# Edge counts in ranges of 250 columns, with the local tiles made again for each pass

## What was changed

The code columns are cut into 50 ranges of 250, two to a PSUM bank, each with a first chunk and a number of passes of its own; a pass has 8 chunks. VectorE makes each pass's local tiles and code tiles into one of two places (the place is the half of the bank), so no local tile is kept, and ScalarE makes none. Bounds of two ranges are packed into one word, which each engine loads at the start of a bank; the counter of passes done is now kept in registers, not computed beforehand. Stores go from four buffers in place of three, and the last step of the normalisation moves from window 15 to window 17.

```diff
-STRIDE = 15
-PART = 5
+STRIDE = 8
 W = 500
+HALF = W // 2
+HALVES = 2 * WINDOWS
...
-        self.code_hot = sb("code_hot", [P, STRIDE, W], BF16)
+        self.code_hot = sb("code_hot", [P, 2, STRIDE, HALF], BF16)
+        self.local_hot = sb("local_hot", [P, 2, STRIDE, WIDE], BF16)
...
-        self.local_hot = sb("local_hot", [P, CHUNKS + PAD, WIDE], BF16)
...
         @block.vector
         def _(v):
-            for k in range(0, FRONT, FRONT_PART):
-                to = m.local_hot[:, k:k + FRONT_PART, :].rearrange("p n (c x) -> p n c x", x=2)
-                nc.vector.tensor_tensor(to, pairs(m.near[:], FRONT_PART, WIDE), ...
-            loaded = load_bounds(v)
+            done = None
             for w in range(WINDOWS):
-                first, end, made = bounds(v, loaded[w])
+                both = load_bounds(v, w)
                 v.wait_ge(numbered, w + 1)
...
+                for h in range(2):
+                    first, passes = bounds(v, both, h)
+                    with v.Fori(0, passes, 1) as p:
+                        chunk = v.snap(first + p * STRIDE).with_bounds(min_val=0, max_val=CHUNKS - 1)
+
+                        v.wait_ge(used, upto(done, p) + ((p + 63) >> 6))
+                        to = m.local_hot[:, h].rearrange("p n (c x) -> p n c x", x=2)
+                        nc.vector.tensor_tensor(to, pairs(m.near[:], STRIDE, WIDE),
+                                                m.lpair[:, bass.ds(chunk, STRIDE), :].unsqueeze(2).to_broadcast([P, STRIDE, WIDE // 2, 2]),
+                                                ALU.is_equal)
+                        to = m.code_hot[:, h].rearrange("p n (c x) -> p n c x", x=2)
+                        nc.vector.tensor_tensor(to, pairs(m.wide[:, w % 3, HALF * h:HALF * h + HALF], STRIDE, HALF),
+                                                m.gpair[:, bass.ds(chunk, STRIDE), :].unsqueeze(2).to_broadcast([P, STRIDE, HALF // 2, 2]),
+                                                ALU.is_equal).then_inc(hot, 1)
+                    done = past(v, done, passes)
...
         @block.tensor
...
+            pe.sem_inc(used, 2)
...
+                both = load_bounds(pe, w)
...
+                for h in range(2):
+                    _, passes = bounds(pe, both, h)
+                    with pe.Fori(0, passes, 1) as p:
+                        pe.wait_ge(hot, upto(done, p))
+                        for j in range(STRIDE):
+                            ins = nc.tensor.matmul(c.ps[0:P, w % 8, HALF * h:HALF * h + HALF], m.local_hot[:, h, j, 0:P],
+                                                   m.code_hot[:, h, j, :], start=False, stop=False)
+                        ins.then_inc(used, 1)
+                    done = past(pe, done, passes)
...
         @block.scalar
         def _(act):
-            groups = list(range(FRONT, CHUNKS, SHARE))
...
-                for j in range(SHARE):
-                    nc.scalar.activation(square[:, j, :], m.near[:, 0:P], ACT.Square, scale=-1.0, bias=m.lcol[:, k + j:k + j + 1]).then_inc(squared, 1)
```

More of the change, by code:

```diff
@@ L37 @@
 CHUNKS = SUPERS * SUB
-STRIDE = 15
-PART = 5
+STRIDE = 8
 PAD = STRIDE - 1
-FRONT = 234
-FRONT_PART = 26
-SHARE = 4
 WIDE = P + 1
 W = 500
+HALF = W // 2
 WINDOWS = N * T // W
+HALVES = 2 * WINDOWS
 COLS = [(0, 418), (418, 416), (834, 416)]
@@ L97, in __init__ @@
             self.f = early.enter_context(nc.sbuf_tensor("codes", [SUPERS, 4, SUB * P], F32))
-            self.marks = early.enter_context(nc.sbuf_tensor("marks", [SUPERS, 3, WINDOWS], F32))
-            self.meets = early.enter_context(nc.sbuf_tensor("meets", [SUPERS, 2, SUB, WINDOWS], F32))
-            self.line = early.enter_context(nc.sbuf_tensor("line", [1, 6, WINDOWS], F32))
-        self.code_hot = sb("code_hot", [P, STRIDE, W], BF16)
+            self.marks = early.enter_context(nc.sbuf_tensor("marks", [SUPERS, 3, HALVES], F32))
+            self.meets = early.enter_context(nc.sbuf_tensor("meets", [SUPERS, 2, SUB, HALVES], F32))
+            self.line = early.enter_context(nc.sbuf_tensor("line", [1, 3, HALVES], F32))
+        self.code_hot = sb("code_hot", [P, 2, STRIDE, HALF], BF16)
+        self.local_hot = sb("local_hot", [P, 2, STRIDE, WIDE], BF16)
+        sb("past_early", [P, 1024], F32)
         self.gpair = sb("gpair", [P, CHUNKS + PAD, 2], I16)
-        self.lpair = sb("lpair", [P, CHUNKS, 2], I16)
-        self.lcol = sb("lcol", [P, CHUNKS], F32)
+        self.lpair = sb("lpair", [P, CHUNKS + PAD, 2], I16)
         self.near = sb("near", [P, WIDE], I16)
         self.wide = sb("wide", [P, 3, W], I16)
-        self.local_hot = sb("local_hot", [P, CHUNKS + PAD, WIDE], BF16)
-        self.counts = sb("counts", [P, 3, T, W // T], F32)
-        self.square = sb("square", [P, 2, SHARE, P], BF16)
-        self.zeros = sb("zeros", [P, P], BF16)
+        self.counts = sb("counts", [P, 4, T, W // T], F32)
+        self.zeros = sb("zeros", [P, W], BF16)
         self.few = sb("few", [128, 18], F32)
@@ L120, in stage_codes @@
     least, most, number, up, down = (m.few[0:SUPERS, SUB * k:SUB * k + SUB] for k in range(5))
-    wbase = m.marks[:, 0, :].unsqueeze(1).to_broadcast([SUPERS, SUB, WINDOWS])
+    wbase = m.marks[:, 0, :].unsqueeze(1).to_broadcast([SUPERS, SUB, HALVES])
     meets, side = (m.meets[:, k] for k in range(2))
     marks = m.marks[:, 1:3, :].rearrange("p a w -> p (a w)")
[L124 to L128, removed]
+    ends = m.few[0:2 * HALVES, 15:16]
+    wide = lambda x: x.unsqueeze(2).to_broadcast([SUPERS, SUB, HALVES])
+    last, first, rows = (m.line[:, k, :] for k in range(3))
+    loaded_x, loaded_e, const, iota, step, turned, maxed = map(c.semaphore, (
+        "loaded_x", "loaded_e", "const", "iota", "step", "turned", "maxed"))
     LOCAL, CODE = 2 + 2 + 1, 2 + 2 + 2
@@ L143, in _ @@
             nc.gpsimd.memset(c.ones[:], 1.0).then_inc(const, 1)
-            nc.gpsimd.iota(m.marks[:, 0, :], [[W, WINDOWS]], base=0, channel_multiplier=0,
+            nc.gpsimd.iota(m.marks[:, 0, :], [[HALF, HALVES]], base=0, channel_multiplier=0,
                            allow_small_or_imprecise_dtypes=True).then_inc(const, 1)
@@ L154, in _ @@
             nc.gpsimd.memset(m.gpair[:, CHUNKS:, :], -1).then_inc(iota, 1)
[L155 to L161, removed]
+            nc.gpsimd.memset(m.lpair[:, CHUNKS:, :], -1).then_inc(iota, 1)
         @block.vector
@@ L177, in _ @@
             v.wait_ge(const, 5)
-            link(nc.vector.tensor_scalar(least, least, float(1 - W), None, ALU.add))
+            link(nc.vector.tensor_scalar(least, least, float(1 - HALF), None, ALU.add))
             link(nc.vector.tensor_scalar(up, number, 1.0, None, ALU.add))
@@ L185, in _ @@
             link(nc.vector.tensor_tensor(side, meets, wide(up), ALU.mult))
-            link(nc.vector.tensor_reduce(marks[:, 0:WINDOWS], side.rearrange("p j w -> p w j"), AX.X, ALU.max))
+            link(nc.vector.tensor_reduce(marks[:, 0:HALVES], side.rearrange("p j w -> p w j"), AX.X, ALU.max))
             link(nc.vector.tensor_tensor(side, meets, wide(down), ALU.mult))
-            link(nc.vector.tensor_reduce(marks[:, WINDOWS:], side.rearrange("p j w -> p w j"), AX.X, ALU.max))
+            link(nc.vector.tensor_reduce(marks[:, HALVES:], side.rearrange("p j w -> p w j"), AX.X, ALU.max))
             v.wait_ge(turned, 6)
-            for k in (3, 4, 5, 0, 1, 2):
-                if k < 3:
-                    v.wait_ge(locals_out, k + 1)
+            for k in range(6):
                 to = (m.lpair if k < 3 else m.gpair)[:, 0:CHUNKS, :].rearrange("p (s j) x -> p s j x", j=SUB)
@@ L195, in _ @@
             v.wait_ge(turned, 7)
-            nc.vector.tensor_reduce(ends, c.ps[0:2 * WINDOWS, 6, 0:SUPERS], AX.X, ALU.max).then_inc(maxed, 1)
-            link(nc.vector.memset(ones, 1.0))
+            nc.vector.tensor_reduce(ends, c.ps[0:2 * HALVES, 6, 0:SUPERS], AX.X, ALU.max).then_inc(maxed, 1)
             v.wait_ge(turned, 8)
-            link(nc.vector.tensor_copy(m.line[:, 0:2, :].rearrange("p a w -> p (a w)"), c.ps[0:1, 7, 0:2 * WINDOWS]))
+            link(nc.vector.tensor_copy(m.line[:, 0:2, :].rearrange("p a w -> p (a w)"), c.ps[0:1, 7, 0:2 * HALVES]))
             link(nc.vector.tensor_scalar(last, last, 1.0, None, ALU.max))
@@ L208, in _ @@
             link(nc.vector.tensor_scalar(rows, rows, float(2 ** 23), float(-2 ** 23), ALU.add, ALU.add))
[L209 to L217, removed]
+            link(nc.vector.scalar_tensor_tensor(m.bounds[:].bitcast(I16), rows, 512.0, first, ALU.mult, ALU.add))
         @block.tensor
@@ L226, in _ @@
             pe.wait_ge(step, MARKS)
-            nc.tensor.transpose(c.ps[0:2 * WINDOWS, 6, 0:SUPERS], marks, c.ident[0:SUPERS, 0:SUPERS]).then_inc(turned, 1)
+            nc.tensor.transpose(c.ps[0:2 * HALVES, 6, 0:SUPERS], marks, c.ident[0:SUPERS, 0:SUPERS]).then_inc(turned, 1)
             pe.wait_ge(maxed, 1)
-            nc.tensor.transpose(c.ps[0:1, 7, 0:2 * WINDOWS], ends, c.ident[0:2 * WINDOWS, 0:2 * WINDOWS]).then_inc(turned, 1)
```

(60 more changed lines are left out.)

## What the kernel has to compute

```python
deg = jax.ops.segment_sum(jnp.ones_like(dst, dtype=x.dtype), dst, num_segments=n)
inv_deg = (1.0 / jnp.clip(deg, 1.0))[:, None]
h = x
for l in range(n_layers):
    neigh = jax.ops.segment_sum(h[src], dst, num_segments=n) * inv_deg
    h = h @ Ws_self[l] + neigh @ Ws_neigh[l] + bs[l]
    ...
```

## Where the time went without the edit

| what | value |
|---|---|
| time, median of 3 | 1644.73 us |
| the profiled execution's own time | 1643.33 us |
| its span in the trace | 1641.6 us |
| TensorE's mean granted clock | 0.958 |
| PE busy | 1485.5 us (90%) |
| DVE busy | 807.0 us (49%) |
| ACT busy | 567.0 us (35%) |
| DVE code tiles, L283 | 75 instructions, 103.1 us |
| DVE local tiles, L270 | 9 instructions, 16.1 us |
| PE products, L316 | 375 matmuls, 91.7 us |
| ACT local tiles, L333 and L335 | 30.1 and 17.1 us |

### One profiled run, no edit

One profiled execution on the slowest core, in us unless ns is written; L12 is line 12 of the kernel. 1 busy time (PEld: TensorE's weight loads), 2 busy tenths in 40 slices (PEclk: granted clock), 3 DMA queues, 4 the chain that ended last, 5 costly groups with the idle time before them and its releaser, 6 DMA issues. The chain is left out here.

```text
span 1641.6 us, 19320 instructions
## 1 busy us (share of the span) xinstructions
PE 1485.5 (90%) x7007; PEld 1204.0 (73%) x7007; DVE 807.0 (49%) x1218; ACT 567.0 (35%) x1095; POOL 329.6 (20%) x267
## 2 busy tenths in 40 slices
PE   1998899899999987978889989999997999979996
PEld 1556887699898766756667664888986988658775
DVE  8996554633223345253654531445456143365564
ACT  6933213211202003444556452432422332153431
POOL 1110003211101002331221210311210400027463
PEclk9999999999999998988999899999998999999998
DMA  2234002300100004035210002310001000033667
GB/s 71 56 69 108 26 1 89 116 26 0 58 1 1 0 3 138 1 95 136 73 69 1 26 1 69 98 52 27 26 1 57 4 26 1 1 104 100 192 104 162
DMA packets 88677, 89.88 MB, mean 55 GB/s; under 512 B 47158, under 2 KB 59320, under 8 KB 88457
## 3 DMA queue, kind: packets, MB, share of 16 engines
q1 hardware_dynamic: 81222, 80.42, 17.3%
q0 software_dynamic: 7360, 8.17, 3.2%
HBM read 53.84 MB, written 30.77 MB: 52 GB/s over the span
## 5 line engine op out<-in xcount | busy, mean ns | idle before, releaser
L1757 PE MATMUL ps<-mix_split,mix_hid 128*125 128x512 f32 (+1 forms) x780 | 186.4, 397 | 4.5 <-DVE routed_y L2544 4.5
L1757 PE MATMUL ps<-graph_w,graph_xt 128*125 128x512 f32 x720 | 176.9, 404 | 10.4 <-PEq L84 6.0
L1757 PEld LDWEIGHTS ps<-mix_split,mix_hid 128*125 128x125 f32 (+1 forms) x780 | 145.1, 187 | 40.8 <-DVE routed_y L2544 5.8
L1757 PEld LDWEIGHTS ps<-graph_w,graph_xt 128*125 128x125 f32 x720 | 136.2, 190 | 45.1 <-issue 6.1
L1757 PE MATMUL ps<-mix_y,mix_split 128*128 128x416 f32 (+1 forms) x792 | 152.9, 352 | 1.2 <-ACT routed_spare L2416 1.2
L1757 PEld LDWEIGHTS ps<-mix_y,mix_split 128*128 128x128 f32 x792 | 148.2, 188 | 4.1 <-ACT routed_spare L2416 1.6
L1565 PE MATMUL ps<-attention_probs,attention_v 125*128 125x250 f32 (+3 forms) x352 | 133.0, 461 | 0.5
L1618 ACT ACTIVATE attention_probs<-ps 125x250 f32<-125x250 f32 (+3 forms) x176 | 74.0, 430 | 101.4 <-PE ps L1551 56.0
L283 DVE TENSOR_TENSOR code_hot<-wide,gpair 125x2500 bf16<-125x2500 int16 x75 | 103.1, 1455 | 1.8 <-issue 1.3
L1550 PE MATMUL ps<-attention_ops 128*125 128x250 f32 (+3 forms) x176 | 99.2, 564 | 2.3 <-issue 1.4
L1675 DVE TENSOR_REDUCE small<-ps 125x1 f32<-125x512 f32 (+3 forms) x144 | 72.7, 548 | 54.3 <-PE ps L1523 33.7
(11 more groups left out here) (406 smaller groups left out, 2455.5 us busy)
## 6 DMA issues: line engine op xcount, KB each, us to landing
mix_raw<-in_L_ffn_W SPq DMA_DIRECT2D x16, 512.0 KB
mix_raw<-in_L_ffn_w SPq DMA_DIRECT2D x16, 512.0 KB, 5.0
adj<-counts SPq DMA_DIRECT2D x25, 218.8 KB
adj<-turned_counts SPq DMA_DIRECT2D x1, 5468.8 KB
sorted_rows<-attention_empty SPq DMA_DIRECT2D x10, 521.0 KB
routed_taken<-sorted_rows SPq DMA_DIRECT2D x5, 1042.0 KB, 5.5
turned_counts<-graph_other SPq DMA_DIRECT2D x20, 218.8 KB
first_nat<-in_L_gnn_Ws_neigh SPq DMA_DIRECT2D x3, 1024.0 KB
```

The lines of the kernel that those rows point to most:

```text
L1757: ins = nc.tensor.matmul(ps, l, r, start=(k == 0), stop=(k == len(pairs) - 1))
```

## On the chip

Change in run time: +11.9%.

The changed kernel takes 1839.01 us (median of 4 runs, 1838.22 to 1840.85) against 1644.78 us before: ratio 1.1187, 95% interval 1.1171 to 1.1202. It is 12% slower.

The account below looks back on a forecast made before the run. VectorE was taken to bound the stage, with the whole program waiting behind it at the barrier. 1644.7 less 34 ideal gain, plus 1 for the later start and 7 for register work, gave 1618 us, range 1608 to 1636.

Parts of the forecast that it names:

- VectorE bounds the stage and its work shrinks: Changed stage: VectorE's tiles set its time; 50 passes of about 1.75 us, 87 us against 121 before, ideal gain 34 us.
- 50 passes: Loops over ranges: 250 columns hold about 825 edges, touching 7 or 8 chunks, so nearly always one pass each; 87 us.
- The register work: VectorE's and TensorE's queues: two loops and a load of bounds per window, mostly hidden, cost 0.15 us a pass, 7 us.
- TensorE's share: TensorE's queue: 0.8 us a window from closing weight load to first product's, some 0.5 us more; 3.0 to 3.9 us a window.
- The way to the other side: Between passes: unhidden bounds loads and register arithmetic plus TensorE's lower clock; 2.6 us a pass, total 1654 us; slower 0.08.
- The lower clock: TensorE's products: half length and more pauses bring the lower clock, part of the slower case at 2.6 us a pass.
- The end of the stage and what follows: Last copy at 140.09, store, barrier and later stages: claimed to stay as they are, no change in time.
- The sum: Whole kernel: time before, less ideal gain, plus later start and register work: 1644.7 - 34 + 1 + 7 = 1618 us.

## Looking back

### Why the prediction was wrong

The forecast was a gain: 1618 us from 1645, range 1608 to 1636. The kernel took 1839.01 us. The main cause is the register arithmetic for the waits' targets. The code reads as if the counter of passes done were kept in a register, and the description of the change says so; it is not. `done` is an expression over the passes of all ranges before, and the built program works that whole sum out again ahead of each pass, on VectorE's queue and on TensorE's, with two more instructions for each range that went before. The trace of the changed kernel shows them: 98 ahead of the last pass, 2450 on each engine. Replacing the target with a constant on both engines took the kernel from 1839.01 to 1616.71 us and removed exactly 4900 executed instructions.

- **VectorE bounds the stage and its work shrinks.** VectorE's work did shrink, but neither its tiles nor any engine's work bounded the stage any more; the sums on the queues did. Its tiles of a pass took 0.68 and 1.19 us to the end. With constants as targets VectorE bounded the stage again: its passes stood 1.70 us apart near the end and 1.79 us on average, against tiles of 1.75 us forecast, and the barrier came 30.7 us earlier than before, against 26 forecast.
- **50 passes.** Right: 400 products in passes of 8.
- **The register work: "0.15 us a pass for all this, 7 us".** This is the step that failed. The forecast saw the two loops and the load of bounds in each window and priced them as a fixed amount, mostly hidden under the tiles. It passed over `done = past(v, done, passes)`, which makes the work grow with each range. The last pass came 9.99 us after the one before on VectorE and 10.84 us on TensorE, against 1.70 us with constants, and the barrier came at 335.67 us in place of 145.13. The fixed part did stay hidden: with constants VectorE had no gap ahead of its tiles near the end. The row that priced TensorE's share (0.8 us from the closing weight load to the next window's first) was read as sequencer time alone, but the closing and the opening product run in it too, and the gaps between the weight loads that end in "issue" are 0.24 and 0.30 us.
- **The way to the other side.** The forecast named register arithmetic on both queues and the lower clock, at 2.6 us a pass and 1654 us. The kind was right. The size was a constant where it should have been a sum: the late passes cost four times that.
- **The lower clock.** The grant was at the lower level (0.50, 1.2 GHz) for most of the stage, in which TensorE paused between passes, and 8 products took 1.92 us in place of 1.08. It went with the pauses and did not cause the loss. With the sum left on VectorE only and constants on TensorE, TensorE's products were just as slow but waited for VectorE each time, and the kernel still took 1819.85 us. In the changed kernel TensorE's sum for a late pass begins 0.6 us (in a new window 1.3 us) after the products ahead have begun, while these still run, and the next products begin 0.05 us after the sum's end. So the slower products lie within the sum's time, and the 19 us between 1819.85 and 1839.01 go with TensorE's longer sums, 252 us of its queue against 213 us of VectorE's.
- **The end of the stage and what follows.** Right within 5 us: from the last copy's start to the barrier 5.07 us, before 5.04; behind the barrier 1500.8 us, before 1496.5.
- **The sum.** Its terms as written make 1618.7, not 1618; nothing hangs on it. That the kernel with constants took 1616.71 us, so near to 1618, is in part luck: it gained 4.7 us more in the stage than forecast, and gave 3.9 us back behind the barrier (1500.4 against 1496.5 us), where no change was forecast. The cause of those 3.9 us is open; runs of that kernel lie up to 6 us apart.

What one such instruction costs shows in two ways. The trace has them one by one: 0.089 us on average from one to the next on VectorE and 0.105 us on TensorE. The passes agree. TensorE's products for the second range of the last three windows start at 284.84, 306.30 and 328.61 us, so the last two windows took 21.46 and 22.31 us. The later one has 2 x 4 = 8 more instructions, so 0.85 / 8 = 0.11 us each. On VectorE a window grew from 12.36 us (113.47 to 125.83) to 20.39 us (290.44 to 310.83) over 11 windows, which is 8.03 / 88 = 0.09 us each. Over the stage, TensorE's last pass began at 328.61 us in place of 108.22 with constants, 220.4 us for 2450 instructions, 0.09 us each, as the first ones were hidden under the tiles.

Why this reads as "issue": the Trainium skill, page Perfetto Trace Analysis, section Sequencer Loop, says that an engine's sequencer pushes engine instructions into a queue, where they wait for their semaphores, and starts a control instruction in ucode. The trace fits this: the sum for VectorE's last pass starts 0.6 us after the local tile before has started, while VectorE still works, the last tile starts 0.41 us after the sum's end, and the gap of 8.20 us ahead of it has no releaser. The page Advanced Engine Details and Errata of the Trainium skill, section Control Flow Timing, puts a branch at about 51 ns and a compare-and-branch at about 108 ns. The 0.089 and 0.105 us measured here for a register instruction are of that order.

The change without its sums is a gain. With one register held and counted up, and nothing else changed, the kernel took 1619.40 us, 1.6% less than before (95% interval 1.4 to 1.7%). One might suspect that fetching the long straight-line code took much of the time. The trace leaves little for it: the instructions of a sum follow one another evenly, and of the steps of over 0.2 us there are 17 on each engine, 7.5 us in all on VectorE and 4.1 us on TensorE.

### What to carry to other kernels

A value carried from one unrolled step to the next should be held in a register that is updated in place; written as an expression of the value before, it may be worked out from the start each time it is used, and its cost then grows with the square of the number of steps. Count the register instructions between two engine instructions of the last step, not of the first, before you call them hidden. In a profile this looks like a stage in which no engine is busy, "issue" stands ahead of the tiles, and the interval grows from step to step while the tiles' instructions keep their length; the instruction total on the page's first line, beside that of a kernel without them, gives their number. The engine named ahead of a tile can mislead here: see whether what it delivers was ready long before.

### What the runs showed of the hardware that was not expected

- Register instructions cost about 0.1 us each on both queues (on average 0.089 us from one to the next on VectorE, 0.105 us on TensorE). Those that stay in the kernel with constants lie hidden under 1.70 us of VectorE's tiles; the 98 that the last range adds do not.
- TensorE's granted clock fell to the 1.2 GHz level when growing pauses stood between its pieces of eight products. Its mean was 1.00 from 20 to 35 us, 0.59 from 35 to 40 us and 0.50 from then on, and these are the pieces around the fall:

```profile
30.57 1.08 PE L293 MATMUL ps<-code_hot,local_hot 125*125 125x250 bf16 x8 [0.79 <-DVE code_hot L268]
33.48 1.08 PE L293 MATMUL ps<-code_hot,local_hot 125*125 125x250 bf16 x8 [1.30 <-DVE code_hot L268]
35.80 1.89 PE L293 MATMUL ps<-code_hot,local_hot 125*125 125x250 bf16 x8 [1.24 <-DVE code_hot L268]
```

- With constants the same pieces came every 1.70 us, and the mean of 40 to 80 us was 1.00. There TensorE paused once for 2.00 us, ahead of the piece at 85.02 us; that piece still took 1.08 us and the next one 1.58 us, and the mean of 80 to 100 us was 0.91.
- The granted clock does not tell all at the start of the stage: in the changed kernel and in the one with constants the first 16 products, from 20.3 us, took 3.63 us, the slow length, at a grant of 1.00. Why is open.
